# The slot table of a routed layer: summed on PE from one-hot rows, in place of a scatter through DRAM

## What was changed

The table in DRAM is gone. DVE splits each slot number into a tile number and a lane, and builds one-hot rows of both in eight parts, each of 8 of the 64 columns of pairs: a compare of 128 x 576 elements, a compare of 128 x 1024 and a product of 128 x 1152, one of them after each of the first three gating products of a tile (tiles 3 to 10). PE adds each part into one PSUM bank by eight matmuls in f32, weights 128 x 128 and 144 columns, between hidden blocks and down product (tiles 5 to 12). DVE copies table and gates out of PSUM in tile 13, and GpSimd gathers the rows of the first three routed tiles while the shared expert still runs. The loops of PE and DVE over the tiles are unrolled. The one-hot and product buffers are double: DVE's second step of a part waits until PE has placed the part two before it.

```diff
@@ ffn_swiglu
+        table, gate = k.sb("table", [P, TILES], I32), k.sb("gate", [P, TILES])
+        rows = k.sb("rows", [P, 4, D])
...
@@ route: sync, gpsimd
-            sp.wait_ge(s["empty"], 3)
-            sp.dma_start(dram["table"].rearrange("(p m) c -> p m c", p=P), empty[:]).then_inc(s["blank"], 16)
...
-            sp.wait_ge(s["blank"], 17)
...
-            pool.iota(empty[:, :, 0], [[0, TILES]], base=B * S, channel_multiplier=1).then_inc(s["empty"], 1)
-            pool.memset(empty[:, :, 1], 0).then_inc(s["empty"], 1)
@@ class Sort
     PAD = NT // 2
+    PART = 8
+    PARTS = 2 * NT // PART
+    WHOLE = 12582912.0
...
-        self.sloti = k.sb("sloti", [P, 2, NT], I32)
+        self.high, self.low = k.sb("high", [P, 3, 2 * NT]), k.sb("low", [P, 2 * NT])
+        self.lanes, self.tiles = k.sb("lanes", [P, P]), k.sb("tiles", [P, TILES])
+        self.lane_hot = k.sb("lane_hot", [P, 2, self.PART, P])
+        self.tile_hot = k.sb("tile_hot", [P, self.PART, TILES])
+        self.held = k.sb("held", [P, 2, self.PART, 2, TILES])
...
-        self.entry = k.sb("entry", [P, NT, 2, 2], I32)
+        self.entry = k.sb("entry", [P, 2 * NT, 2])
...
+        self.psE = k.ps("psE", [P, 2, TILES])
...
-    def pool_scatter(self, pool):
-        pool.wait_ge(self.s["slots"], 4)
-        for t in range(NT):
-            for n in range(2):
-                pool.indirect_dma_start(out=self.dram["table"], in_=self.entry[:, t, n, :], in_offset=None,
-                                        out_offset=bass.IndirectOffsetOnAxis(ap=self.sloti[:, n, t:t + 1], axis=0)
-                                        ).then_inc(self.soft["entries"], 16)
-        pool.wait_ge(self.soft["entries"], 16 * 2 * NT)
...
+    def dve_part(self, dve, c, step):
+
+        at = slice(self.PART * c, self.PART * (c + 1))
+        if step == 0:
+            shape = [P, self.PART, TILES]
+            if c >= 1:
+                dve.wait_ge(self.s["held"], c + 1)
+            dve.tensor_tensor(self.tile_hot[:], self.tiles[:].unsqueeze(1).to_broadcast(shape),
+                              self.high[:, 2, at].unsqueeze(2).to_broadcast(shape), ALU.is_equal).then_inc(self.s["tile"], 1)
+        elif step == 1:
+            shape = [P, self.PART, P]
+            if c >= 2:
+                dve.wait_ge(self.s["placed"], c)
+            dve.tensor_tensor(self.lane_hot[:, c % 2], self.lanes[:].unsqueeze(1).to_broadcast(shape),
+                              self.low[:, at].unsqueeze(2).to_broadcast(shape), ALU.is_equal).then_inc(self.s["lane"], 1)
+        elif step == 2:
+            shape = [P, self.PART, 2, TILES]
+            dve.wait_ge(self.s["tile"], c + 2)
+            dve.tensor_tensor(self.held[:, c % 2], self.tile_hot[:].unsqueeze(2).to_broadcast(shape),
+                              self.entry[:, at, :].unsqueeze(3).to_broadcast(shape), ALU.mult).then_inc(self.s["held"], 1)
+
+    def pe_place(self, pe, c):
+        pe.wait_ge(self.s["lane"], c + 2)
+        pe.wait_ge(self.s["held"], c + 2)
+        for n in range(self.PART):
+            mm = pe.matmul(self.psE[:].rearrange("p v m -> p (v m)"), self.lane_hot[:, c % 2, n, :],
+                           self.held[:, c % 2, n].rearrange("p v m -> p (v m)"), start=(c == 0 and n == 0),
+                           stop=(c == self.PARTS - 1 and n == self.PART - 1), skip_group_check=True)
+        mm.then_inc(self.s["placed"], 1)
+
+    def dve_table(self, dve):
+        dve.wait_ge(self.s["placed"], self.PARTS + 1)
+        dve.tensor_scalar(self.table[:], self.psE[:, 0, :], float(B * S), None, ALU.add).then_inc(self.s["ready"], 1)
+        dve.tensor_copy(self.gate[:], self.psE[:, 1, :]).then_inc(self.s["ready"], 1)
+        dve.wait_ge(self.s["ready"], 6)
@@ dve_slots
-        dve.tensor_copy(self.sloti[:], self.slotf[:]).then_inc(s["slots"], 1)
+        slot = self.slotf[:].rearrange("p c t -> p (c t)")
+        dve.tensor_scalar(self.high[:, 0], slot, 1.0 / P, 0.5 / P - 0.5, ALU.mult, ALU.add).then_inc(s["slots"], 1)
+        dve.wait_ge(s["slots"], 4)
+        dve.tensor_scalar(self.high[:, 1], self.high[:, 0], self.WHOLE, None, ALU.add).then_inc(s["slots"], 1)
+        dve.wait_ge(s["slots"], 5)
+        dve.tensor_scalar(self.high[:, 2], self.high[:, 1], -self.WHOLE, None, ALU.add).then_inc(s["slots"], 1)
+        dve.wait_ge(s["slots"], 6)
+        dve.scalar_tensor_tensor(self.low[:], self.high[:, 2], -float(P), slot, ALU.mult, ALU.add).then_inc(s["slots"], 1)
...
@@ shared_expert: gpsimd, tensor, vector
+    LATE = 5
...
-            sort.pool_scatter(pool)
+            pool.wait_ge(sort.s["ready"], 6)
+            for n in range(3):
+                pool.indirect_dma_start(out=rows[:, n, :], out_offset=None, in_=dram["rows"],
+                                        in_offset=bass.IndirectOffsetOnAxis(ap=table[:, n:n + 1], axis=0)
+                                        ).then_inc(s_soft["got"][n], 16)
...
-            with pe.Fori(0, NTT // 2 - 1) as i:
-                hidden(2 * i + 1, 1)
-                down(2 * i, 0)
-                hidden(2 * i + 2, 0)
-                down(2 * i + 1, 1)
-            hidden(NTT - 1, 1)
-            down(NTT - 2, 0)
+            for i in range(1, NTT):
+                hidden(i, i % 2)
+                if 0 <= i - LATE < sort.PARTS:
+                    sort.pe_place(pe, i - LATE)
+                down(i - 1, 1 - i % 2)
             down(NTT - 1, 1)
...
                     dve.tensor_tensor(act_f[:, hb % 2, :], psG[:, hb % 2, 1, 0:TT], sil[:, hb % 2, :], ALU.mult
                                       ).then_inc(s["act"], 1)
+                    if part is not None:
+                        sort.dve_part(dve, part, hb)
                     if hb:
                         low(hb - 1)
...
-            sort.dve_plan(dve, n)
-            with dve.Fori(1, NTT // 2 - 1) as i:
-                gated(2 * i + 1, 1)
-                add(2 * i, 0)
-                gated(2 * i + 2, 0)
-                add(2 * i + 1, 1)
-            gated(NTT - 1, 1)
-            add(NTT - 2, 0)
+            for i in range(3, NTT):
+                c = i - LATE + 2
+                gated(i, i % 2, c if 0 <= c < sort.PARTS else None)
+                add(i - 1, 1 - i % 2)
+                if i == 3:
+                    sort.dve_plan(dve, n)
+                if i == LATE + sort.PARTS:
+                    sort.dve_table(dve)
             add(NTT - 1, 1)
@@ routed_experts: sync, gpsimd, tensor, vector
-            sp.dma_start(listed[:], dram["table"].rearrange("(m p) c -> m p c", p=P)).then_inc(s["listed"], 16)
...
-            pool.wait_ge(s["table"], 2)
-            for n in range(3):
-                gather(Step(0, n))
...
-            pe.wait_ge(s["slots"], 3)
-            for c in range(2):
-                mm = pe.transpose(psX[:, P * c:P * c + TILES], slots[:, c, :], ident[0:TILES, 0:TILES])
-            mm.then_inc(s["slotsT"], 1)
-            pe.wait_ge(s["table"], 3)
...
-            dve.wait_ge(s["listed"], 17)
-            dve.tensor_copy(slots[:, 0, :], listed[:, :, 0]).then_inc(s["slots"], 1)
-            dve.tensor_copy(slots[:, 1, :], listed[:, :, 1].bitcast(F32)).then_inc(s["slots"], 1)
-            dve.wait_ge(s["slotsT"], 2)
-            dve.tensor_copy(table[:], psX[:, 0:TILES]).then_inc(s["table"], 1)
-            dve.tensor_copy(gate[:], psX[:, P:P + TILES]).then_inc(s["table"], 1)
-            dve.wait_ge(s["table"], 3)
```

More of the change, by code:

```diff
@@ L1912, in ffn_swiglu @@
             route(nc, a, res, ident, xh, xl, hot, first, second, w_h, w_l, dram, s_soft)
-            shared_expert(nc, a["out"], res, ident, xh, xl, hot, first, second, w_h, w_l, weights_due, weights_at, load_plan, dram, s_soft)
-        routed_experts(nc, a["out"], ident, weights_due, weights_at, load_plan, dram, s_soft)
+            shared_expert(nc, a["out"], res, ident, xh, xl, hot, first, second, w_h, w_l, table, gate, rows, weights_due, weights_at, load_plan, dram, s_soft)
+        routed_experts(nc, a["out"], ident, table, gate, rows, weights_due, weights_at, load_plan, dram, s_soft)
 def route(nc, a, res, ident, xh, xl, hot, first, second, w_h, w_l, dram, s_soft):
@@ L1923, in route @@
         none = k.sb("none", [P, D])
-        empty = k.sb("empty", [P, TILES, 2], I32)
-        s = {n: k.sem(n) for n in "raw hi wt bias share none filler empty blank".split()}
+        s = {n: k.sem(n) for n in "raw hi wt bias share none filler".split()}
         router.weights_there = s["wt"], 2
@@ L2009, with __init__ @@
     PAD = NT // 2
-    def __init__(self, k, hot, gates, weights_due, weights_at, load_plan, dram, s_soft):
-        self.hot, self.due, self.at, self.load_plan, self.dram, self.soft = hot, weights_due, weights_at, load_plan, dram, s_soft
+    PART = 8
+    PARTS = 2 * NT // PART
+    WHOLE = 12582912.0
+    def __init__(self, k, hot, gates, table, gate, weights_due, weights_at, load_plan):
+        self.hot, self.due, self.at, self.load_plan = hot, weights_due, weights_at, load_plan
```

(54 more changed lines are left out.)

## The computation

```python
xf = x.reshape(-1, d)                                   # 4096 x 256, after a layer norm
sg = jnp.einsum('td,sdh->tsh', xf, sw1)
su = jnp.einsum('td,sdh->tsh', xf, sw3)
shared_out = jnp.einsum('tsh,shd->td', jax.nn.silu(sg) * su, sw2)
logits = xf @ router_w.T + experts_bias
rw, sel = jax.lax.top_k(logits, K)                      # K = 2 of E = 8
rw = jax.nn.softmax(rw.astype(jnp.float32), axis=-1)
cw = (jax.nn.one_hot(sel, E) * rw[..., None]).sum(axis=1)
g = jnp.einsum('td,edh->teh', xf, w1)
u = jnp.einsum('td,edh->teh', xf, w3)
moe_out = jnp.einsum('te,teh,ehd->td', cw, jax.nn.silu(g) * u, w2)
h = h + (moe_out + shared_out).reshape(b, l, d)
```

## Where the time went without the edit

| what | us |
|---|---|
| median of 3 runs (lowest, highest) | 1855.98 (1854.17, 1857.92) |
| the profiled execution, and its span | 1858.51, 1856.7 |
| busy over the span: PE, DVE, ACT, POOL | 1327.8, 952.9, 635.4, 636.9 |
| matmuls of the shared expert, first start to last end | 1298.7 to 1452.3 |
| the 64 indirect stores of the table, first to last start | 1323.9 to 1406.7 |
| 1380 to 1407: PE busy, DVE busy, of 27.00 | 26.55, 11.42 |
| 1324 to 1350: PE busy, DVE busy, of 26.00 | 21.67, 14.12 |

### Profiler output for the unedited kernel

How to read it: one execution, slowest core, us unless ns; L and a number is a source line. 1 busy time by engine, 2 the same in 40 slices (tenths; PEclk the granted TensorE clock), 3 DMA queues, 4 the chain that set the end, 5 groups by cost and what they waited for, 6 DMA issues and landing times. The chain is left out here.

```text
span 1856.7 us, 32911 instructions
## 1 busy us (share of the span) xinstructions
PE 1327.8 (72%) x10821; PEld 1027.5 (55%) x10822; DVE 952.9 (51%) x1883; ACT 635.4 (34%) x1175; POOL 636.9 (34%) x581
## 2 busy tenths in 40 slices
PE   0499489999887557154540798634899699999997
PEld 0287355555554534143330576622899578887886
DVE  0667576666662544657774454654544233333332
ACT  0167144455554122133220244112334133333332
POOL 7144355555400001123347000200372145454453
PEclk9799679999999878577765899867999799999999
DMA  1034786666620000033323342031010553444431
GB/s 28 19 117 157 212 245 206 210 219 227 206 56 8 7 0 0 19 113 106 108 80 81 83 110 51 9 115 48 17 30 29 186 165 53 116 117 117 116 51 27
DMA packets 122917, 179.37 MB, mean 97 GB/s; under 512 B 26068, under 2 KB 83868, under 8 KB 122820
## 3 DMA queue, kind: packets, MB, share of 16 engines
q1 hardware_dynamic: 94260, 117.18, 20.9%
q0 software_dynamic: 28560, 60.91, 12.7%
HBM read 104.76 MB, written 74.31 MB: 96 GB/s over the span
## 5 line engine op out<-in xcount | busy, mean ns | idle before, releaser
L1366 DVE TENSOR_REDUCE att_top<-att_psS 128x4 f32<-128x512 f32 (+2 forms) x192 | 196.7, 1041 | 115.2 <-PE att_psS L1255 115.1
L1337 ACT ACTIVATE att_prob<-att_psS 128x1024 f32<-128x1024 f32 (+1 forms) x192 | 169.7, 886 | 200.9 <-PE att_psS L1275 200.9
L2419 POOL DMA_INDIRECT out<-ffn1c_y,ffn1c_table x72 | 114.5, 1590 | 179.7 <-ACT ffn1c_y L2532 107.2
L1249 PE MATMUL att_psS<-att_ka,att_qa 48*128 48x384 f32 (+3 forms) x512 | 108.6, 434 | 25.0 <-DMA att_ka<-k_parts 20.5
L2560 DVE TENSOR_TENSOR ffn1c_hid<-ffn1c_psG,ffn1c_sil 128x512 f32<-128x512 f32 x72 | 49.8, 692 | 144.8 <-PE ffn1c_psG L2460 144.8
L1304 PE MATMUL att_psO<-att_prob,values 128*32 128x512 f32 (+3 forms) x1024 | 102.1, 472 | 18.1 <-ACT att_outT L1343 18.1
L1269 PE MATMUL att_psS<-att_qa,att_ka 50*128 50x256 f32 (+3 forms) x512 | 100.2, 404 | 19.1 <-DVE att_top L1366 19.1
L2460 PE MATMUL ffn1c_psG<-ffn1c_w_h,ffn1c_xh 128*128 x288 | 98.4, 423 | 10.4 <-DMA ffn1c_w_l<-experts_lo 4.8
L521 PE MATMUL qkv_psQ<-qkv1p_w_qk_hi,qkv_xTh 128*128 128x512 f32 x64 | 29.1, 547 | 96.5 <-DVE qkv_xTl L692 96.5
L1249 PEld LDWEIGHTS att_psS<-att_ka,att_qa 48*128 48x128 f32 x512 | 52.9, 203 | 80.7 <-issue 29.5
L2408 POOL DMA_INDIRECT ffn1c_rows<-normed_rows,ffn1c_table x72 | 70.6, 980 | 78.1 <-DVE ffn1c_gate L2580 53.5
(11 more groups left out here) (381 smaller groups left out, 3677.3 us busy)
## 6 DMA issues: line engine op xcount, KB each, us to landing
prep_raw<-in_w_all POOLq DMA_DIRECT2D x27, 512.0 KB, 3.7
experts_hi<-prep_hi POOLq DMA_DIRECT2D x27, 512.0 KB, 3.9
experts_lo<-prep_lo POOLq DMA_DIRECT2D x27, 512.0 KB, 5.8
ffn1c_w_h<-experts_hi SPq DMA_DIRECT2D x8, 1536.0 KB, 7.0
ffn1c_w_l<-experts_lo SPq DMA_DIRECT2D x8, 1536.0 KB, 11.2
qkv_near<-near_keys SPq DMA_DIRECT2D x32, 320.0 KB, 4.3
q_parts<-qkv_part SPq DMA_DIRECT2D x8, 1024.0 KB, 4.0
k_parts<-qkv_part SPq DMA_DIRECT2D x16, 512.0 KB, 5.5
```

The source lines that it names most:

```text
L1249: pe.matmul(psS[:, bank, g, col:col + cols], qa[r, u % LOADED, q, P * i:P * (i + 1)], ka[r, u % LOADED, q, 0:cols], start=True, stop=True, ...
L1337: act.activation(dst, src, ACT.Exp, scale=0.25).then_inc(s["exp"], 1)
L1366: dve.tensor_reduce(dst, src, AX.X, ALU.max).then_inc(s["max"], 1)
L2419: pool.indirect_dma_start(out=rows_out, in_=y[:, t.buf, :], in_offset=None, out_offset=bass.IndirectOffsetOnAxis(ap=table[:, t.value:t.val ...
```

## Expected

PE was taken to set the pace in the shared expert; 8 us placing + 7 stalls + 0.5 slot splitting - 1.5 at the routed stage's start = +14 us, so 1870 us, range 1861 to 1878.

## On the chip

| | kernel before | changed kernel |
|---|---|---|
| median us (lowest, highest; runs) | 1856.92 (1854.17, 1857.92; 4) | 1875.13 (1872.72, 1882.69; 4) |
| profiled span | 1856.7 | 1880.9 |
| first product of the shared expert starts | 1298.7 | 1300.0 |
| from there to its last hidden product | 147.7 | 170.7 |
| from there to the routed stage's first hidden product | 25.1 | 24.5 |

A forecast was written before the change was run, and what follows sets the result against it.

The forecast's parts named there:

- the size of the placing: Shared expert, on PE: 64 placing matmuls of 144 columns, 0.14 us each by estimate, cost 8 us (6 to 9).
- DVE's wait behind the placing: Shared expert: DVE's second step waits for PE's placing two parts back, stalling PE 1.2 us in six tiles, 7 us.
- the scatter that was removed: GpSimd's 64 table stores end 45 us before PE does; removing them frees nothing the end waits for.
- the gain at the start of the routed stage: Before the first routed product: 0.35 us from the table's read, perhaps 1 us from three gathers fewer; 1.5 us counted.
- The strongest way to the other side: Weights land much faster (6 us saved), placing falls into PE's waits, unrolling removes stalls: then 1850 us; faster 5%.
- slot splitting: Splitting slot numbers into tile and lane, work the change adds: 0.5 us.

The follow-up runs named there:

- both edits: Changed kernel with one-hot rows and products in float32r and each part placed a tile sooner, against the kernel before: 1865.84 us, ratio 1.0049.

## Afterwards

### Why the prediction was right, with one term half its size

**That the kernel would become slower, and where.** The forecast was 1870 us (1861 to 1878), slower by 14 us, all of it in the shared expert. Measured were 1875.13 us, a ratio of 1.0107 (1.0076 to 1.0139), or 19.9 us. In the profile the shared expert's products took 170.7 us in place of 147.7. **The main cause is the work put on PE, the engine that sets the pace there: the products that sum the one-hot rows into the table (here: the placing) are 128 instructions, 1.87 us for each of eight parts, 15.0 us in all.** With one-hot rows and products in float32r, so that each part took 0.85 us, the kernel was 11.7 us above the kernel before in place of 19.9 (by the medians 13.2 in place of 18.2), and the stretch 8.9 us shorter, where eight parts lose 8.2.

**What failed: the size of the placing.** The prediction put the 64 placing products at 8 us (6 to 9). Measured were 15.0. It divided the time of an embedding stretch by the count in its row, 32 instructions of 512 columns in 15.4 us, and took each instruction for a product; even so its 0.14 us for 144 columns makes 9.0 for 64, not 8. The code of the embedding has two products for each of eight groups, 16 in all: an f32 product stands in the profile as two matmul instructions. The count of the row and the count in the code had to be set side by side; then 0.99 us for 512 columns gives 0.28 for 144, and 64 of them 18 us, above the 15.0 but on the right side. The Trainium skill, "FP8 and Floating Point Precision", section "TensorE Precision Notes", says that true FP32 takes four passes through the array; an estimate from it at 2.4 GHz is 4 x 144 columns = 0.24 us a product, 15.4 us in all. The trace agrees: 1.87 us for eight products, 0.23 each, at a granted clock of 1.00.

**What held: DVE's wait behind the placing; its size held partly by luck.** The prediction followed one semaphore: the lane compare of a part waits for the placing two parts back, which PE does in the same tile after its fourth hidden block, so DVE stands and afterwards is late with gating products, by 1.2 us a tile for six tiles, 7 us. The trace shows DVE idle for 23.8 us in six waits. From placing to placing PE took 59.48 us in five tiles; five tiles of before at 8.81 (two take 17.63) and five placings of 1.87 make 53.4, so 1.2 us a tile. With each part placed one tile sooner and DVE's work as it was, the wait was gone: from the first placing to the eighth PE took 75.15 us in place of 81.76, and the kernel was 14.5 us above in place of 19.9. But the 1.2 was reached by two errors that met. The prediction called DVE's work behind the placing "near 7 us", against 5.8 that PE leaves it; the durations that it names add up to 6.2. And it lacked a link: at every second tile ACT loads a function table for 1.28 us, after a copy that waits for DVE's last gating product, and the next gating product then starts 0.79 us later. The stalls alternate accordingly: over 10.51 us of instructions (72 at 0.12 and sixteen in 1.87) a tile with the load took 1.7 us more, one without it 0.8 to 1.1.

**What held: nothing comes from the scatter that was removed.** GpSimd's 64 stores ended 45 us before PE's work, and nothing at the end waited for them.

**What was too high, and in part of the wrong sign: the gain at the start of the routed stage.** It was put at 1.5 us: 0.35 for the table's read, 1 for three gathers fewer beside the weights. It was 0.5: from the last hidden product to the first routed one 24.5 us in place of 25.1 (before rounding 24.54 and 25.07), and over the profiles of all variants with early gathers 24.5 to 25.2, so even 0.5 is not clear of what differs from run to run. PE turned the first rows 14 us before it could use them and waited for the first expert's weights, as predicted. Those were issued 1.1 us sooner (12.3 us after the last hidden product in place of 13.4), but landed 12.0 us after their issue in place of 11.5. With the early gathers put back behind the shared expert, in one profile, they landed after 11.2 us and the whole took 23.7. The early gathers thus gave nothing, and may have cost up to a microsecond.

**The strongest way to the other side** was placing hidden in waits that PE has anyway, weights landing 6 us sooner, and stalls removed by unrolling. None of the three came. PE does wait 3.4 us while DVE makes the load plan, but the work stands behind such a wait and not in it: with each part placed one tile sooner the first placing started 3 us after that wait had ended (1342.26 and 1339.28) and took its full 1.87 us. The kernel before with its loops unrolled kept its stretch of 147.6 us and a ratio of 0.9987 (0.9971 to 1.0002), and the weights took 12.0 us, not 5.5.

**The sum, in the profiled executions:** 15.0 placing, 6.9 stalls, 1.1 up to the fourth addition, -0.5 at the start of the routed stage; +1.3 ahead of the shared expert and +0.5 behind are within what differs from run to run, since the shared expert started at 1292.4 to 1300.0 in the seven profiles. Together 24.3, as the spans differ (24.2). The 1.1, for which the prediction had 0.5 of slot splitting, is made of four things. PE's wait for DVE in the second tile is 0.8 us longer (2.07 against 1.24). Behind it the granted clock was 0.51 for 3 us, which cost 1.4, and the kernel before had no such drop there. The wait at the load plan is 0.7 shorter (3.43 against 4.11), and the fourth tile is one of the shorter kind, 0.5 less. The timed runs say 19.9, with an interval that reaches from 14 to 26; the profiled execution was the slowest of its four (1882.69 us, the others 1872.72 to 1875.88), and where the others are shorter is not shown. So there is luck in the number, too: the profile's 24 us would lie beyond the 1878 at which the range ended.

With both edits the kernel stayed 9.1 us above the kernel before (1.0049, 1.0035 to 1.0063). Whether a version that also places its parts in PE's idle time comes out even was not tried.

### What to carry to other kernels

Work that leaves an idle engine for the one that sets the pace was paid in full here, although it removed a trip through DRAM; first look for what waited for the trip. A row's count is of instructions, not of calls: before a price per call is taken from it, set it beside the loop in the code. And work that fits another engine's idle time by its sum still delays the end if a buffer of two makes it wait for something that comes late in the same tile; one step of distance more took that away. A saving read from one profile also has to be set beside the granted clock: 2.3 us of the 8.5 that the sooner placing seemed to give were clock.

### What the runs showed of the hardware

- A float32r product of 144 columns was no shorter in proportion to its columns: eight took 0.85 us, 0.106 each, against 0.12 for 256 columns. The f32 pairs cost 0.117 for each instruction. So dropping from two instructions to one was worth 1.02 us a part, while the narrow width was worth little.
- DVE's compare and product with broadcast operands took 1.22 us for 1024 columns and 1.35 for 1152 (0.75 for 576), close to the line through its plain operations, 0.16 us + 1.02 ns a column (0.42 for 256, 0.69 for 512); writing float32r changed nothing.
- ACT loads its table, 1.28 us, at each turn of its loop, once in two tiles. In the kernel before, tiles take 8.58 and 9.05 us in turn, so the load can cost 0.47 us there at most; in the changed kernel 12.18 and 11.29, once the copy ahead of it came late. No run took the load away.
- Whether TensorE's clock falls behind a wait differed between runs of nearly the same code. After waits of 2.07 and 3.43 us the changed kernel ran 3 us at a granted clock of 0.5, with matmuls of 256 columns 0.21 us apart; the run with each part placed a tile sooner had the same two waits (2.07 and 3.42) and ran on at 1.00, 0.12 us apart.
- The second weight load of the first expert (1536 KB) landed 12.0 to 12.7 us after its issue in four profiles with three row gathers made earlier, and after 11.2 to 11.5 in three without. The cause is open.
